# The second attention's projection split by batch and put into the stages on either side of it

## The edit

The projection's stage of its own is gone. A class `Heads` makes the projection of one batch: 8 products of 512 tokens (4 for q, with one unit each, and 4 for k, with two units each: 12 units) and 8 value products, one of each taken as a pair. ScalarE now writes the high part straight from PSUM with the bias, and makes the middle part as well; GpSimd does neither. Batch 0 runs in the experts' stage, its pairs interleaved on VectorE with the additions of batch 1's gathers. Batch 1 runs in the score stage, around the first three relative products; the rows wait for its end (`proj.s_res`, `proj.s_v`). The loads of the first four heads open the score stage. The buffer `dev` is cleared by GpSimd, and of `prob` only the padding is cleared. Some buffers move: `vz` is allocated for the whole program and shares its room with `w2` and `dn`; `wo` takes a part of `pre`. `project_heads` and `norm_transpose` are removed; their lines are left out of the diff below. The diff, cut to its core:

```diff
+        self.vz = self.sb("vz", [P, NH * KB * HD])
+        self.qd1 = nc.dram_tensor("qd1", (3, NH, HD, S), BF16, kind="Internal").ap()
+        self.kd1 = nc.dram_tensor("kd1", (3, NH, HD, 2, S), BF16, kind="Internal").ap()
         self.relk = self.sb("relk", [KS, P], BF16)
         self.relv = self.sb("relv", [P, 2, HD])
...
+class Heads:
+    RES = 4
+    def __init__(self, k, ctx, b, deep, banks, vbanks):
+        self.k, self.b, self.deep, self.banks, self.vbanks = k, b, deep, banks, vbanks
+        self.vz = k.vz[:, :].rearrange("p (n k d) -> p n k d", n=NH, k=KB)
+        self.res = k.sb(f"res1{b}", [P, self.RES, 512], ctx=ctx)
+        self.parts = k.sb(f"parts1{b}", [P, deep, 3, 512], BF16, ctx=ctx)
+        self.s_mm, self.s_hi, self.s_res, self.s_mid, self.s_lo, self.s_mmv, self.s_v = (
+            k.sem(f"s_h{b}" + n) for n in ("mm", "hi", "res", "mid", "lo", "mmv", "v"))
+        self.s_st = [k.sem(f"s_h{b}st{n}") for n in range(deep)]
+        self.prods, self.units = [], []
+        for q in (2 * b, 2 * b + 1):
             for c in range(DC):
+                self.units.append((len(self.prods), q, k.qd1, b * H + HG * c, c))
+                self.prods.append((c * P, q))
+            for c in range(DC):
+                for z in range(2):
+                    self.units.append((len(self.prods), q, k.kd1[:, :, :, z, :], b * H + HG * c, 2 + 2 * z + c))
+                self.prods.append((D + c * P, q))
+    def of(self, n):
+        return [i for i, u in enumerate(self.units) if u[0] == n]
+    def product(self, pe, n):
+        k, nc = self.k, self.k.nc
+        o, q = self.prods[n]
+        deep = len(self.banks)
+        if n >= deep:
+            pe.wait_ge(self.s_res, self.of(n - deep)[-1] + 1)
+        for c in range(DC):
+            last = nc.tensor.matmul(k.ps[:, self.banks[n % len(self.banks)], :], k.w1[:, c, o:o + P], k.xT[:, c, q * 512:(q + 1) * 512],
+                                    start=(c == 0), stop=(c == DC - 1))
+        last.then_inc(self.s_mm, 1)
+    def half(self, t):
+        return self.k.ps[:, self.vbanks[t % 2], 0:D]
+    def value(self, pe, t):
+        k, nc = self.k, self.k.nc
+        o = (self.b * KB + t) * P
+        if t >= 2:
+            pe.wait_ge(self.s_v, t - 1)
+        for c in range(DC):
+            last = nc.tensor.matmul(self.half(t), k.xT[:, c, o:o + P], k.w1[:, c, 2 * D:3 * D], start=(c == 0), stop=(c == DC - 1))
+        last.then_inc(self.s_mmv, 1)
+    def high(self, act, i):
+        k, nc = self.k, self.k.nc
+        n, col = self.units[i][0], self.units[i][-1]
+        act.wait_ge(self.s_mm, n + 1)
+        if i >= self.deep:
+            act.wait_ge(self.s_st[i % self.deep], 16 * (i // self.deep))
+        nc.scalar.activation(self.parts[:, i % self.deep, 0, :], k.ps[:, self.banks[n % len(self.banks)], :], ACT.Identity,
+                             bias=k.bc1[:, col:col + 1], scale=1.0).then_inc(self.s_hi, 1)
+    def middle(self, act, i):
+        nc = self.k.nc
+        act.wait_ge(self.s_res, i + 1)
+        nc.scalar.activation(self.parts[:, i % self.deep, 1, :], self.res[:, i % self.RES, :], ACT.Copy).then_inc(self.s_mid, 1)
+    def residue(self, dve, i):
+        k, nc = self.k, self.k.nc
+        n, col = self.units[i][0], self.units[i][-1]
+        dve.wait_ge(self.s_hi, self.of(n)[-1] + 1)
+        if i >= self.RES:
+            dve.wait_ge(self.s_mid, i - self.RES + 1)
+            dve.wait_ge(self.s_lo, i - self.RES + 1)
+        nc.vector.scalar_tensor_tensor(self.res[:, i % self.RES, :], k.ps[:, self.banks[n % len(self.banks)], :], k.bc1[:, col:col + 1],
+                                       self.parts[:, i % self.deep, 0, :], ALU.add, ALU.subtract).then_inc(self.s_res, 1)
+    def low(self, dve, i):
+        nc = self.k.nc
+        dve.wait_ge(self.s_mid, i + 1)
+        dve.wait_ge(self.s_res, i + 1)
+        nc.vector.tensor_tensor(self.parts[:, i % self.deep, 2, :], self.res[:, i % self.RES, :], self.parts[:, i % self.deep, 1, :],
+                                ALU.subtract).then_inc(self.s_lo, 1)
+    def values(self, dve, t):
+        nc = self.k.nc
+        dve.wait_ge(self.s_mmv, t + 1)
+        nc.vector.tensor_tensor(self.vz[:, self.b * H:(self.b + 1) * H, t, :], self.half(t).rearrange("p (h d) -> p h d", d=HD),
+                                self.k.bv1[:, :].rearrange("p (h d) -> p h d", d=HD), ALU.add).then_inc(self.s_v, 1)
+    def store(self, sp, i):
+        n, q, dst, h0, _ = self.units[i]
+        o = (q % 2) * 512
+        sp.wait_ge(self.s_lo, i + 1)
+        sp.dma_start(dst[:, h0:h0 + HG, :, o:o + 512].rearrange("a h d t -> (h d) a t"),
+                     self.parts[:, i % self.deep, :, :]).then_inc(self.s_st[i % self.deep], 16)
+    def stored(self, sp):
+        for n in range(self.deep):
+            sp.wait_ge(self.s_st[n], 16 * ((len(self.units) - 1 - n) // self.deep + 1))
...
+        front = ([("project", 0), ("project", 1), ("relative", 0), ("relative", 1)] + [("project", 2), ("relative", 2)] +
+                 [("project", n) for n in range(3, 9)])
+        order = front + list(steps())
         ring = [s for s in order if s[0] in ("turn", "relative", "band", "heads")]
...
+                def bands_in(m):
+                    sp.wait_ge(s_bo[m // 2 % 2], 16 * (m // 4 + 1))
+                    if m >= 3:
+                        sp.wait_ge(s_max, 2 * m - 4)
+                    else:
+                        sp.wait_ge(s_zero, 1)
+                    o = SIDE + m % 3 * 2 * WPITCH
+                    i = m // 2 % 2 * HQ + m % 2 * 2
+                    sp.dma_start(dev[:, o:o + 2 * WPITCH].rearrange("p (h w) -> p h w", h=2)[:, :, 0:2 * P],
+                                 skew_u[i:i + 2].rearrange("h p w -> p h w")).then_inc(s_dev[m % 3], 16)
+                def band_out(n):
+                    sp.wait_ge(s_band, n + 1)
+                    for m in (2 * n - 4, 2 * n - 3):
+                        if m >= 0:
+                            sp.wait_ge(s_dev[m % 3], 16 * (m // 3 + 1))
+                    sp.dma_start(skewed(skew_u, n % 2 * HQ, HQ), band).then_inc(s_bo[n % 2], 16)
+                for c in range(2 * TERMS):
+                    load(sp, 0, c, s_lq[0], s_lk[0])
+                for i in (0, 1):
+                    proj.store(sp, i)
+                band_out(0)
+                band_out(1)
+                bands_in(0)
+                bands_in(1)
+                for i in (2, 3):
+                    proj.store(sp, i)
+                bands_in(2)
+                band_out(2)
+                for i in range(4, len(proj.units)):
+                    proj.store(sp, i)
+                for step in range(1, PAIRS + 2):
+                    if step + 2 < PAIRS:
+                        bands_in(step + 2)
                     if 0 <= step - 2 < PAIRS:
                         m = step - 2
                         sp.wait_ge(s_po[m % 3], 16 * (m // 3 + 1))
...
@@ -1272,6 +1142,9 @@
                 job = 0
                 for step in order:
+                    if step[0] == "project" and step[1] < len(proj.prods):
+                        proj.product(pe, step[1])
+                        proj.value(pe, step[1])
                     if step == ("row", 0):
...
@@ -1347,7 +1220,15 @@
             def _(act):
                 job = 0
                 for step in order:
-                    if step[0] == "row":
+                    if step[0] == "project":
+                        n = step[1]
+                        if n < len(proj.prods):
+                            for i in proj.of(n):
+                                proj.high(act, i)
+                        if n:
+                            for i in proj.of(n - 1):
+                                proj.middle(act, i)
+                    elif step[0] == "row":
                         t = step[1]
                         act.wait_ge(s_max, t + 1)
...
@@ -1438,13 +1325,11 @@
             @block.vector
             def _(dve):
-                nc.vector.memset(ps[:, 7, :], 0.0)
-                nc.vector.memset(dev[:, :], 0.0).then_inc(s_clear, 1)
-                nc.vector.memset(prob[:, :], 0.0).then_inc(s_clear, 1)
...
@@ -1458,6 +1343,18 @@
                 job = 0
                 for step in order:
+                    if step[0] == "project":
+                        n = step[1]
+                        if n < len(proj.prods):
+                            for i in proj.of(n):
+                                proj.residue(dve, i)
+                            proj.values(dve, n)
+                        if n:
+                            for i in proj.of(n - 1):
+                                proj.low(dve, i)
+                        if n == len(proj.prods):
+                            dve.wait_ge(proj.s_v, KB)
+                            nc.vector.memset(ps[:, 7, :], 0.0).then_inc(s_clear, 1)
                     if step == ("row", 0):
...
+                for i in range(len(proj.units)):
+                    proj.store(sp, i)
```

(142 more changed lines are left out.)

287 lines of the change are left out of this document (35 added, 252 removed).

## The program it belongs to

```python
x = x + _L0_attn_ref(_layernorm(x), ...)
x = x + _L0_xattn_ref(ctx_1024, _layernorm(x), ...)
x = x + _L0_ffn_ref(_layernorm(x), ...)      # 8 experts, F = 896, top 2, a capacity
x = x + _L1_attn_ref(_layernorm(x), ...)
x = x + _L1_xattn_ref(_layernorm(x), ctx_1024, ...)
x = x + _L1_ffn_ref(_layernorm(x), ...)

def _L1_attn_ref(x, W_qkv, b_qkv, W_out, b_out, rel_emb_k, rel_emb_v):   # x: (2, 1024, 256)
    idx = jnp.arange(s)
    dist = jnp.clip(idx[None, :] - idx[:, None], -R, R) + R              # R = 64
    pe_k = rel_emb_k[dist]
    pe_v = rel_emb_v[dist]
    qkv = (x @ W_qkv + b_qkv).reshape(b, s, 3, H, hd)                    # H = 16, hd = 16
    qkv = jnp.transpose(qkv, (2, 0, 3, 1, 4))
    q, k, v = (qkv[0], qkv[1], qkv[2])
    q = q / jnp.sqrt(jnp.asarray(hd, x.dtype))
    score = jnp.einsum('bhqd,bhkd->bhqk', q, k) + jnp.einsum('bhqd,qkd->bhqk', q, pe_k)
    attn = jax.nn.softmax(score, axis=-1)
    ctx = jnp.einsum('bhqk,bhkd->bhqd', attn, v) + jnp.einsum('bhqk,qkd->bhqd', attn, pe_v)
    ctx = jnp.transpose(ctx, (0, 2, 1, 3)).reshape(b, s, d)
    return ctx @ W_out + b_out
```

## Baseline

| | us |
|---|---|
| median of 3 runs | 1791.18 |
| lowest, highest | 1789.99, 1793.26 |
| the profiled execution | 1791.92 (its span 1789.8) |
| busy in the span: PE, DVE, ACT, POOL | 1561.7, 1029.1, 881.7, 576.5 |

### Profiler output for the unedited kernel

One profiled execution on the slowest core, in us unless ns is written; L12 is line 12 of the kernel. 1 busy time (PEld: TensorE's weight loads), 2 busy tenths in 40 slices (PEclk: granted clock), 3 DMA queues, 4 the chain that ended last, 5 costly groups with the idle time before them and its releaser, 6 DMA issues. The chain is left out here.

```text
span 1789.8 us, 34340 instructions
## 1 busy us (share of the span) xinstructions
PE 1561.7 (87%) x12792; PEld 1070.5 (60%) x12792; DVE 1029.1 (57%) x2084; ACT 881.7 (49%) x1468; POOL 576.5 (32%) x839
## 2 busy tenths in 40 slices
PE   7689889877579999999849299999999999997988
PEld 4333333256368767776725277777777777776544
DVE  6677777345332111111247688888788888883556
ACT  4156656722321111111136387888788888873421
POOL 3411111113213000000334356555555555543111
PEclk9799999987779999999969599999999999999999
DMA  4811111030024234211225596878868788645101
GB/s 148 236 29 24 24 31 17 1 130 27 33 74 136 67 109 165 66 68 57 79 63 182 157 224 194 208 200 204 207 191 203 192 207 208 183 140 181 48 12 36
DMA packets 209796, 213.06 MB, mean 119 GB/s; under 512 B 19651, under 2 KB 187217, under 8 KB 209505
## 3 DMA queue, kind: packets, MB, share of 16 engines
q1 hardware_dynamic: 204769, 197.24, 40.3%
q0 software_dynamic: 4864, 13.64, 2.2%
HBM read 128.82 MB, written 81.81 MB: 118 GB/s over the span
## 5 line engine op out<-in xcount | busy, mean ns | idle before, releaser
L1456 DVE CUSTOM_DVE_ANT_0 prob<-ps,dev 128x1024 f32<-128x1024 f32 x256 | 311.6, 1218 | 0.2 <-PE ps L1268 0.2
L1353 ACT ACTIVATE prob<-prob,nmax 128x1024 f32<-128x1024 f32 x256 | 293.2, 1146 | 16.6 <-DVE nmax L1456 16.6
L1285 PE MATMUL ps<-cst,prob 128*128 128x128 f32 x2048 | 279.3, 278 | 1.1 <-ACT prob L1353 0.8
L2121 PE MATMUL ps<-xeT,w 128*128 128x384 f32 (+2 forms) x896 | 256.3, 448 | 5.1 <-DVE hT L2257 4.4
L1285 PEld LDWEIGHTS ps<-cst,prob 128*128 128x128 f32 x2048 | 228.3, 141 | 43.2 <-issue 21.0
L1470 DVE COPY probT<-ps 128x512 f32<-128x512 f32 x256 | 176.4, 689 | 105.2 <-PE ps L1285 105.2
L1002 ACT ACTIVATE pT<-ps 128x512 f32<-128x512 f32 (+3 forms) x384 | 166.1, 495 | 118.5 <-PE ps L958 116.1
L2121 PEld LDWEIGHTS ps<-xeT,w 128*128 128x128 f32 x896 | 177.1, 199 | 77.7 <-DVE hT L2257 4.8
L1040 DVE TENSOR_REDUCE nmax<-ps 128x1 f32<-128x128 f32 (+7 forms) x256 | 184.0, 753 | 68.3 <-PE ps L937 67.0
L2168 ACT ACTIVATE xT_c<-ps 128x256 f32<-128x256 f32 (+2 forms) x98 | 46.6, 476 | 326.3 <-PE ps L2121 326.3
L1360 ACT ACTIVATE probT<-ps 128x512 f32<-128x512 f32 x256 | 151.3, 591 | 103.5 <-PE ps L1285 103.3
(11 more groups left out here) (316 smaller groups left out, 2189.6 us busy)
## 6 DMA issues: line engine op xcount, KB each, us to landing
dev<-skew_u SPq DMA_DIRECT2D x128, 256.0 KB, 3.5
skew_p<-prob SPq DMA_DIRECT2D x128, 256.0 KB, 3.3
w<-in_L_ffn_w SPq DMA_DIRECT2D x30, 896.0 KB, 5.8
skew_u<-cst SPq DMA_DIRECT2D x64, 256.0 KB, 3.9
pre<-skew_p SPq DMA_DIRECT2D x128, 128.0 KB, 3.0
qs<-qd SPq DMA_DIRECT2D x96, 128.0 KB, 3.8
ks<-kd SPq DMA_DIRECT2D x48, 256.0 KB, 5.7
qd<-parts SPq DMA_DIRECT2D x16, 384.0 KB, 2.5
```

The source lines that it names most:

```text
L1285: last = nc.tensor.transpose(ps[:, ring_bank(job), kb * P:(kb + 1) * P], prob_tile(t, (4 * h + kb) * P, (4 * h + kb + 1) * P), k.c("ident"))
L1353: nc.scalar.activation(prob_tile(t, 0, S), prob_tile(t, 0, S), ACT.Exp, bias=nmax[:, t % 4:t % 4 + 1], scale=-1.0).then_inc(s_exp, 1)
L1456: nc.vector.tensor_tensor_reduce(out=prob_tile(t, 0, S), in0=scores, in1=dev_tile(t), scale=-1.0, scalar=3.0e38, op0=ALU.add, op1=ALU.min, ...
L2121: last = nc.tensor.matmul(ps[:, a + z * wide + h, 0:cols], w[:, j, c, f * P:(f + 1) * P], xeT[:, c, h * cols:(h + 1) * cols], start=(c == ...
```

## A guess before measuring

It took VectorE's work to bound the first half (33 us from 911), then PE's pairs the second: start near 951, plus 20, 3, 2 and 5 us, rows near 982 to 984, about 33 us won: 1758 us, range 1747 to 1774.

## Timing with the edit

New time over old: 0.9887, so faster.

| | before | after |
|---|---|---|
| median, us | 1790.7 (1789.99 to 1793.26) | 1770.4 (1768.36 to 1771.2) |
| ratio of after to before | | 0.9887, 95% interval 0.9869 to 0.9905 |
| the profiled execution (span) | 1791.92 (1789.8) | 1768.36 (1766.6) |
| first product of batch 1's projection | within the stage that starts at 940.47 | 949.72 |
| first row's maximum | 1017.66 | 994.82 |

20.3 us are won, all of it ahead of the row loop. In the two profiled executions the first maximum lies 22.8 us earlier.

The account below looks back on a forecast made before the run.

Parts of the forecast that it names:

- the 33 that I summed: Whole kernel: rows start near 982 to 984 us instead of 1017.66, so about 33 us come through to the end.
- SyncE's queue: Score stage, batch 1: 5 us for stores standing in SyncE's queue behind band transfers that wait for GpSimd.
- The first half: Experts' stage, batch 0: VectorE has 33 us from 911, to 944; after 5 us and the barrier, batch 1 starts near 951.
- The second half's work: Score stage, batch 1: eight pairs 20 us, the lower clock 3 us, the relative products 2 us.
- The price of a pair: Projection on PE at full speed: 2.4 us for a product and its values, 39 us for 16 pairs.
- My terms, 20, 3, 2 and 5 us: Score stage: eight pairs, lower clock, relative products and SyncE queue, in that order, from batch 1's first product to the rows.
- The way to the other side: Both halves: chains of waits, pairs of 5 us, held stores; second half 65 us instead of 30, about 1796 us; slower: 0.04.
- The clearing of dev and prob: Between projection and rows: the memsets, with the second barrier and the drain, are gone or hidden; no size of their own.
- The row loop: After the first row's maximum: unchanged, fills the rest, so the about 33 us won ahead come through to the end.

## Afterwards

### Why the prediction came out as it did

I gave 1758 us, with 1747 to 1774; the kernel takes 1770.4 us. The direction and the mechanism, two halves of the projection hidden behind other waits, were right, and the gain was 20 us instead of the 33 that I summed. The step that was off is the term for SyncE's queue: 5 us in the sum, 18.2 us of waits in the run. A pair below is one product for q or k with one value product, eight pairs a batch.

**The main cause of the gain.** The first half of the projection runs while GpSimd's gathers of the other batch trickle in, and the second half while the loads of the first heads and the band make their way. Measured by undoing each: with the first half put behind the gathers the kernel took 1790.4 us, 20.0 more; with the second half put ahead of the loads and relative products 1783.7 us, 13.3 more. With both undone it took 1802.6 us, 12.5 more than the kernel before. So 33 us of overlap are won and about 13 given back, which makes the 20. The trace of that last kernel shows two places for the 13: TensorE stands idle for 11 us between the halves, and the loads are waited for at the end. No run divides it further.

**The first half: right.** I had VectorE carry 33 us of work from 911 us on and the next stage's first product at 951; it came at 949.7. That is luck in part, as two errors cancel in it. Batch 0 was turned (transposed into `xT`) at 905.7 us, 5.5 earlier. 2.8 of these were there at 858 us already, a difference between runs, and the rest fits its normalising having been moved ahead. And the work took about 39 us, with PE waiting 5.65 us for the normalising of the third group of four tiles and ScalarE 3.94 us for that group's statistics.

**The second half's work: right.** I took 25 us for eight pairs, the start at the lower clock and the relative products. With a ring long enough that nothing waits for a store, it took 27.5 us. The price of a pair, 2.4 us, was a little low: at full clock the pairs before started 2.58 us apart (products at 945.23 and 947.81 us), since the 33 records counted in 10 us include those cut by its ends.

**SyncE's queue: 5 us in the sum, 18.2 us of waits measured.** I had the rows start 31 to 33 us after the stage's first product; it was 45.1. (My terms, 20, 3, 2 and 5 us, add to 30 and so to 981 us, not to 982 to 984; by them the gain would have been 36.7 us and the time 1754.5.) ScalarE's high parts waited 7.2, 8.0 and 3.0 us for stores. Two things make them late. First, the twelve loads of q and k (2.4 MB) are issued back to back at the stage's start and fill the transfer engines for 19 us at about 125 GB/s; all that is issued later stands behind them. The sum had no term for them: in the kernel before they were issued one by one between the stores, and that mixture moved 220 to 300 GB/s. The loads of k were no faster there (130 GB/s from 993 to 998 us), but stores went beside them. Second, the ring of parts has five slots, so from the sixth unit on each high part must wait for the store of five units before, and stores 2 and 3 are issued behind the bands (the skewed relative products, on their way through device memory). Both had to go together: a ring of twelve slots alone gave 1766.2 us, another order alone 1765.6, moving the k loads alone 1771.4, the ring with an order made for it 1759.2 us and 32.5 us from first product to first maximum, which is what I had given.

**The way to the other side.** I gave 0.04 to a slower kernel, by a second half of 65 us, through stores held by SyncE's fixed order and TensorE left at its lower clock. Its price was mis-summed: 65 us from 951 put the first maximum at 1016 us, just ahead of the 1017.66 before, which is about 1790 us and not 1796. The held stores did come, at 45 us and not at 65. The clock did fall: in 974 to 976 us, after 5.26 us in which PE had waited, the granted clock was 0.50 (1.2 GHz), and a product's four records took 3.62 us instead of 1.88. But it followed from the waits and went with them; with the long ring the stretches from 960 to 980 us are at 1.00.

**The clearing of dev and prob** was not a term of its own. Put back on VectorE in the changed kernel it made the way from the stage's first product to the first maximum 1.4 us longer.

**The row loop**: 772.1 us behind the first maximum before, 771.8 after. What was won ahead of it came through whole.

### What to carry to other kernels

When transfers that used to be spread between others are put at the head of a stage, price them by their own rate in that place and count them as time for which the queue is shut to all that is issued later. A producer whose ring has fewer slots than the units in flight while the queue is shut will stop: lengthen the ring and order the queue by need at the same time, as either alone mostly moved the wait here (5.5 and 2.2 us of 45.1 won singly, 12.6 together). To see what an overlap is worth, undo each part and both; the kernel with both undone shows what the new arrangement costs.

### What the runs showed of the hardware

- **Loads into 16 partitions at a time are slow.** The loads of k write 16 partitions in rows of 4 KB: 119 to 129 GB/s with the transfer engines at 1.0. Stores that read 128 partitions reached 351 GB/s in the same queue. Cut so that the loads in flight go round six groups of 16 partitions, the same bytes moved at up to 197 GB/s; the order of the reads and the number of transfers, 24 for 6, changed with it. In the kernel before, among stores, the loads of k moved 130 GB/s and the whole 263. The Trainium skill has this in SBUF — State Buffer, "Door 1: The DMA port swizzle": the bandwidth depends on how many of the 16 ports the partitions reach, and partitions 0 to 15 reach four of them, 104 GB/s measured there for 1 MiB. The trace agrees in kind, with 119 to 129 GB/s for loads of which two may overlap.
- **GpSimd draws out VectorE's low parts.** These take 0.68 us each with GpSimd idle. In the changed kernel two of them took 2.97 us while GpSimd made the second band (L1272, L1275). The lines are VectorE's and GpSimd's of one timeline:

```profile
973.33 1.05 POOL L1272 TENSOR_TENSOR cst<-cst,pre 128x512 f32<-128x512 f32 x1 [11.43 <-DMA skew_u<-cst]
973.44 2.97 DVE L587 TENSOR_TENSOR parts<-res,parts 128x512 bf16<-128x512 f32 x2
...
974.46 1.41 POOL L1275 TENSOR_TENSOR cst<-cst,pre 128x508 f32<-128x508 f32 x1
```

  Where the loads and bands were moved behind the projection, GpSimd was idle beside the batch's last four low parts, and they took 2.49 us; in the kernel with the ring of 12 and the new order, with GpSimd at work, the same four took 4.82 us:

```profile
978.36 2.49 DVE L587 TENSOR_TENSOR parts<-res,parts 128x512 bf16<-128x512 f32 x4
```

  The residues (L580), which read PSUM, one 128x512 operand in SBUF and a column of biases, kept their 0.75 us: in the same kernel one at 971.16 us took 0.74 us within a GpSimd addition that ran from 970.76 to 972.17. The Trainium skill says in SBUF — State Buffer, "Who interferes with whom", that a VectorE instruction with two inputs in SBUF contends with a GpSimd instruction that reads SBUF. The low part is such an instruction, and the traces agree.
